# Edge-conditioned graph layer: three PSUM banks for the picked rows and two for the sums, in place of two and three

## What was changed

The number of `picked` banks becomes a constant of 3 and the number of `sums` banks goes from 3 to 2; the bank index and the semaphore value that TensorE waits for follow. No instruction of any engine is added or removed.

```diff
-SUMB = 3
+SUMB = 2
+PICKB = 3
...
-        picked = [ps(f"picked{i}", [P, BANK]) for i in range(2)]
+        picked = [ps(f"picked{i}", [P, BANK]) for i in range(PICKB)]
         sums = [ps(f"sums{i}", [P, BANK]) for i in range(SUMB)]
...
-                if g >= 2:
-                    pe.wait_ge(s_sel, g - 1)
+                if g >= PICKB:
+                    pe.wait_ge(s_sel, g - PICKB + 1)
...
-                    to = picked[g % 2][:, (t - first) * C * HIGHS:(t - first + 1) * C * HIGHS]
+                    to = picked[g % PICKB][:, (t - first) * C * HIGHS:(t - first + 1) * C * HIGHS]
...
-                                        picked[g % 2][:, 0:(stop - first) * C * HIGHS].rearrange("p (t c h) -> p t c h", c=C, h=HIGHS),
+                                        picked[g % PICKB][:, 0:(stop - first) * C * HIGHS].rearrange("p (t c h) -> p t c h", c=C, h=HIGHS),
```

## The computation

```python
h  = relu(_layernorm(x))                                  # (3125, 16)
hid = silu(edge_attr @ W1 + b1)                           # (100000, 64)
We  = (hid @ W2 + b2).reshape(-1, 16, 16)
msg = einsum('ei,eio->eo', h[src], We)
aggr = segment_sum(msg, dst) / maximum(segment_sum(1, dst), 1)
out = silu(_layernorm(aggr + h @ root + bias, ln_w, ln_b) + h)
result = x + out
```

## Where the time went without the edit

| | before |
|---|---|
| median of 3 runs | 527.99 us (527.58 to 529.06) |
| profiled execution, own time | 527.52 us |
| its span | 525.5 us |
| TensorE matmuls busy | 461.5 us (88%) |
| TensorE weight loads busy | 389.2 us (74%) |
| VectorE busy | 409.2 us (78%) |
| ScalarE busy | 184.3 us (35%) |
| GpSimd busy | 318.4 us (61%) |

### One profiled run, no edit

How to read it: one execution, slowest core, us unless ns; L and a number is a source line. 1 busy time by engine, 2 the same in 40 slices (tenths; PEclk the granted TensorE clock), 3 DMA queues, 4 the chain that set the end, 5 groups by cost and what they waited for, 6 DMA issues and landing times.

```text
span 525.5 us, 13368 instructions
## 1 busy us (share of the span) xinstructions
PE 461.5 (88%) x4813; PEld 389.2 (74%) x4813; DVE 409.2 (78%) x1339; ACT 184.3 (35%) x345; POOL 318.4 (61%) x311
## 2 busy tenths in 40 slices
PE   0518999999999999999999999999999999999453
PEld 0317898888888888888887887887887878878253
DVE  6407788898888888888888888888878788778545
ACT  2201332332334333433343433444444444445302
POOL 5377776676777766676667577777778777000000
PEclk9977999999999999999999999999999999999855
DMA  6846543434334343433334233243233232000000
GB/s 172 139 89 180 152 106 94 109 74 113 84 102 98 79 107 79 102 75 95 90 69 107 61 78 83 63 88 72 63 87 68 53 61 44 2 2 2 2 1 16
DMA packets 31777, 41.56 MB, mean 79 GB/s; under 512 B 11171, under 2 KB 17051, under 8 KB 31698
## 3 DMA queue, kind: packets, MB, share of 16 engines
q1 hardware_dynamic: 21100, 37.50, 25.0%
q0 software_dynamic: 9568, 2.47, 7.6%
q10 hardware_dynamic: 1030, 0.56, 0.4%
HBM read 39.81 MB, written 0.70 MB: 77 GB/s over the span
## 4 chain that ended last, share of the span: by engine, by line
PE 51%; DVE 26%; issue 12%; DVEq 5%; DMA 4%; SPq 1%; ACT 0%
PE picked L499 21%; PE sums L517 16%; DVE acc L760 8%; DVE mx L711 7%; PE zps L538 7%; PE hps L482 6%; DVE hot L702 4%; DVE prod L738 3%; DMA total_table<-span_total 3%; DVEq L752 2%; DVEq L277 1%; DMA base_sb<-node_table 1%; PE hps L622 1%; PE picked L622 1%; DVEq L775 1%
## 5 line engine op out<-in xcount | busy, mean ns | idle before, releaser
L372 POOL DMA_INDIRECT mx<-x_table,src_sb x299 | 311.6, 1042 | 128.3 <-issue 85.7
L499 PE MATMUL picked<-pick_hi,hot 128*128 128x208 f16 x970 | 195.7, 256 | 28.4 <-DVE mx L711 24.1
L499 PE MATMUL picked<-pick_lo,hot 128*128 128x208 f16 x970 | 194.5, 255 | 0.0
L517 PE MATMUL sums<-prod,hid 128*65 128x80 f32 (+8 forms) x1568 | 191.5, 260 | 0.0
L418 ACT ACTIVATE s_sb<-sums 65x480 f32<-65x480 f32 (+5 forms) x206 | 108.4, 535 | 204.5 <-PE sums L517 200.8
L517 PEld LDWEIGHTS sums<-prod,hid 128*65 128x65 f32 x1568 | 160.1, 138 | 0.9
L711 DVE TENSOR_REDUCE mx<-picked 128x32 f32<-128x416 f32 (+1 forms) x255 | 143.0, 563 | 19.2 <-PE picked L499 17.0
L499 PEld LDWEIGHTS picked<-pick_hi,hot 128*128 128x128 f16 x970 | 95.9, 99 | 65.9 <-DVE mx L711 36.2
L760 DVE TENSOR_TENSOR acc<-z_sb,acc 128x4 f32 (+8 forms) x784 | 109.1, 165 | 36.7 <-DVE acc L760 22.4
L738 DVE TENSOR_TENSOR prod<-mx,within 128x512 f32<-128x512 f32 (+8 forms) x98 | 106.1, 1084 | 8.1
L499 PEld LDWEIGHTS picked<-pick_lo,hot 128*128 128x128 f16 x970 | 95.8, 99 | 1.8
(11 more groups left out here) (73 smaller groups left out, 69.5 us busy)
## 6 DMA issues: line engine op xcount, KB each, us to landing
pix<-pick_table SPq DMA_DIRECT2D x24, 320.0 KB
pix<-pick_table SPq DMA_DIRECT2D x24, 287.5 KB
mx<-x_table,src_sb POOLq DMA_INDIRECT x299
pix<-pick_table SPq DMA_DIRECT2D x15, 288.0 KB
pix<-pick_table SPq DMA_DIRECT2D x15, 258.8 KB
pix<-pick_table SPq DMA_DIRECT2D x10, 352.0 KB
ea<-edge_t SPq DMA_DIRECT2D x48, 66.0 KB
pix<-pick_table SPq DMA_DIRECT2D x10, 316.2 KB
```

The lines of the kernel that those rows point to most:

```text
L372: pool.indirect_dma_start(out=mx[:, n % MXB * TB + t, :], out_offset=None, in_=x_table, in_offset=bass.IndirectOffsetOnAxis(ap=src_sb[:, a ...
L499: last = nc.tensor.matmul(to, hot[n % HOTB][:, c, at:at + P], part[:, c, :, :], start=(c == 0 and part is pick_hi), stop=(c == 1 and part ...
L517: last = nc.tensor.matmul(sums[g % SUMB][0:HX, (t - first) * cols:(t - first + 1) * cols], hid[:, n % HB * TB + t, :], product(n)[:, t, :, ...
```

## A guess before measuring

TensorE and VectorE hold each other up in turn; the gain is capped by VectorE's 17.0 us idle for picks, after which VectorE would be the bound. Sum: 528.0 - 9 = 519.0 us, range 513.5 to 526.5.

## Measured

Change in run time: -1.5%.

The changed kernel took 520.35 us (520.13 to 521.08, 4 runs) against 528.10 us for the kernel before in the same comparison (4 runs): a ratio of 0.9854, 95% interval 0.9836 to 0.9871, or 7.75 us. The span of the profiled execution went from 525.5 to 518.1 us.

The account below looks back on a forecast made before the run.

Parts of the forecast that it names:

- TensorE's lead over VectorE: In the loop, a third picked bank lets TensorE lead by one more slot, about 0.58 us of reduction; gain about 9 us.
- a little over half: Share of VectorE's 17.0 us idle for picks taken as gain, about 9 us; the start and the products' waits stay.
- VectorE's dry spell behind the messages: In the loop, VectorE lacks filled banks behind TensorE's messages; the backlog from one more slot of lead should cover this.
- The price of the third bank of sums: ScalarE mostly stands ready when a sums bank is full: nothing in the loop, under 1 us at the end.
- The rival that the forecast named: Eviction queues behind an activation or message eviction; one bank in three of 206 starts 0.2 us late: 14 us, 533 us; slower 0.06.
- The start: First reductions run right behind the picks, so the waits there stay; no size given.

## Looking back

### Why the prediction was right, and where its reasons missed

**That TensorE's lead over VectorE is the gain: right, and the main cause.** The forecast said that a third bank for the picked rows lets TensorE lead by one more slot and so takes out the waits between the two engines. The changed kernel took 520.35 us against 528.10. With three banks in rotation but TensorE still waiting for the reduction two banks back, it took 528.28 against 527.55. So the whole gain is the loosened wait. Between 60 and 450 us the profile puts 19.9 us of the weight loads' idle time down to the reduction before, 7.7 us after, and 18.9 us with the lead held back. A part of each is a fixed gap of 0.33 us behind the hidden-layer matmuls, which stands in every kernel; without it the waits are 16.3, 4.7 and 15.9 us. The Trainium skill, "Perfetto Trace Analysis", section "Optimization Strategy", reads the same gap coming back for a stretch, on the engine that should be saturated, as a possible sign of too few buffers in SBUF or PSUM. The trace agrees: cut into the 24 intervals between the message evictions, numbered from 0, every interval from 1 to 21 had a gap of 0.31 to 0.85 us in TensorE's weight loads, 10 to 11 us after the eviction, and from interval 11 on it went with the third bank.

**The size, 9 us against 7.75: near, but made up of two terms that were off.** The forecast took a little over half of VectorE's 17.0 us of idle time for picks as the worth of the lead, and nothing for the lost bank of sums. Intervals 1 to 22 became 7.86 us shorter together. The lost bank cost about 1.9 us of that, an estimate that is worked out below, so the lead alone was worth about 9.8 us. "A little over half" had no sum behind it, and its coming near is in part luck. What bounds the lead is seen stretch by stretch. From 223 us on, in interval 9, the chain of waits after the change is TensorE's own: with a VectorE made 28 us lighter, two banks and three gave 133.30 and 133.87 us for the seven intervals 12 to 18, the changed kernel 133.82, the kernel before 136.60. Of VectorE's 12.8 us of idle time after the change 7.6 stand in the intervals from 15 on: it waits there for an engine that has almost no wait for a bank left, and no further bank can use that time. From 89 to 223 us, in intervals 1 to 9, the chain is VectorE's. Intervals 4 to 7 gained only 0.78 us; with the lighter VectorE and three banks they were 3.45 us shorter still (67.75 and 64.30 us). The same section of "Perfetto Trace Analysis" in the Trainium skill says that the most contended engine can change over a kernel, and the stretches here agree.

**That the gain comes from carrying a backlog through VectorE's dry spell behind the messages: right only in the first rounds, and there not for the reason given.** The forecast held that the backlog of filled banks covers the time in which VectorE stands idle behind the messages. In intervals 1 to 3 VectorE had 0.65 us of such waits, and the gain was 2.25 us. About 1.1 us of it is TensorE running further ahead of VectorE: measured from the message eviction, VectorE began its comparison with the window of destinations 7.3 us later in interval 4 before and 8.4 us later after. With a lead of three granted only to the picks of even batches, and so taken back ahead of the messages, the kernel took 521.12 us against 527.55 and so kept most of the gain. In intervals 1 to 3 it kept nothing (49.39 us against 49.38 before and 47.13 with the full change): there the wait only moved, to one of 1.26 us at the first pick of the odd batch. From interval 4 on it was as fast as the full change. So what counted from there on was the bank at the place where TensorE stood, 10 us after the messages, and not a backlog held through them. The dry spell shrank all the same: it was 0.31 us in intervals 11 to 13 and is gone there after the change, and 1.20 us in interval 20, where 0.89 us are left.

**The price of the third bank of sums, counted as nothing in the loop and under 1 us at the end: right at the end, missed in the loop.** With two banks for the sums and no longer lead the kernel was 0.13% slower (interval 0.04 to 0.23%), 0.7 us. In its trace 0.85 us lie in one interval, the last full round, behind the last picks, where a bank holds only two tiles and the weight loads of the sums wait for ScalarE 0.29 us at a time: this is where the forecast had put it. What it left out is 1 us in intervals 16 to 21. The hidden layer's weight loads waited 6.74 us there in both kernels with three banks for the sums and 7.72 to 7.93 us in all four with two; for what, the profile doesn't name. With the lead held at two this did not show in the time, as TensorE's waits for the reduction became shorter by as much. With the lighter VectorE, which has no wait for the reduction left there, the same six intervals took 119.62 us with three banks for the sums and 120.76 us with two. In the changed kernel the waits of the sums at the end, 1.28 us, also used up what the lead gained there, a wait of 1.16 us for the reduction: that interval took 21.91 us against 21.86. The 1.0 and the 0.85 us are the 1.9 us above, an estimate from one profiled execution each; a kernel with three banks for both was not measured. The rival that the forecast named, an eviction that starts late in one of every three banks and costs 14 us, did not appear: ScalarE's idle time after the change still ended with the sums for 188.7 of 195.8 us.

**The start: rightly counted for nothing.** The first message eviction came at 64.76 us against 64.31.

### What to carry to other kernels

Where two engines hand buffers to each other and both stand idle for the other in turn, one more buffer can turn the alternating waits into time, even when it must be taken from another ring; take it from the ring whose reader is found waiting at nearly every handover, as ScalarE was for the sums (172 of 206). Ask stretch by stretch which engine will be the limit once the waits are gone: idle time left on the other is no reserve. A price that is tested with the gain held back can hide behind the waits that the gain would remove, so read it also where these waits are gone.

### What the runs showed of the hardware that was not expected

Three banks in rotation at an unchanged lead of two took 248.22 us against 248.28 before in intervals 1 to 3 and 12 to 21, and 0.25 us were lost in intervals 4 to 11, nearly all in one of them, so that the distance between the bank being written and the one being read showed no gain of its own here.

A name in the column of releasers is not yet a cause. A wait put down to the one-hots (1.26 us) in fact ended with a reduction 0.11 us ahead of the load. And the 0.33 us ahead of the first pick behind a hidden-layer matmul were put down to the reduction, to the one-hots or to nothing, depending on what had ended shortly before, while their length stayed the same in six kernels. The end times in the timeline, and the same place in a second kernel, decide over the name.
